# Norms seeded into PSUM by ScalarE, and every second distance row searched in two steps

## The edit

For pairs 0 to 2 of each row, ScalarE writes the halved column norms (`z_half`) into the two banks of PSUM, and TensorE adds six matmuls to what stands there; pair 3 keeps its two `pick` matmuls. Pairs rotate over three bank pairs, and there are three row buffers. Even rows are searched in two steps: VectorE takes the maxima of 64 segments of 64 values and the eight best of them; the row is stored to DRAM; GpSimd fetches the four best segments with four indirect DMAs; VectorE searches those 256 values, and GpSimd works out the node numbers. Odd rows are searched as before. The scaled features now stand in `h1` itself.

```diff
+SEGMENTS = 64
+TWO_STEP = 2
+PICKED = 3
...
+    rows_d = [nc.dram_tensor(f"rows_{x}", (P * SEGMENTS, SEG), F32, kind="Internal").ap() for x in "ab"]
...
+        z_half = region("z_half", 64, [P, N])
+
+        rows = [region(f"rows{m}", o, [P, N]) for m, o in enumerate((0, 16, 80))]
...
+        pair_bank = [4 + 2 * (n % 2) if n < PAIRS else (2, 4, 6)[n % 3] for n in range(len(pairs))]
+        held, pair_before = {}, []
+        for n, bank in enumerate(pair_bank):
+            pair_before.append(held.get(bank))
+            held[bank] = n
+        pair_after = {before: n for n, before in enumerate(pair_before) if before is not None}
+        unheld = [n for n in range(1, len(pairs)) if pair_before[n] is None and pairs[n][1] != PICKED]
+        seeds = [0]
+        for n in range(len(pairs)):
+            if n in pair_after and pairs[pair_after[n]][1] != PICKED:
+                seeds.append(pair_after[n])
+            if n == PAIRS - 1:
+                seeds += unheld
+        seed_no = {n: m for m, n in enumerate(seeds)}
+
+        def pair_banks(n):
+            return psum[:, pair_bank[n]:pair_bank[n] + 2, :].rearrange("p b n -> p (b n)")
+
+        def by_segments(t):
+            return t % 2 == 0
+
+        def whole_before(t):
+            return t // 2
...
+            def store_row(t):
+
+                i, k = divmod(t, K)
+                if i > 0:
+                    sp.wait_ge(cand_in[k // 2], i * NEAR * DMA)
+                for n, q in sorted((pair_no[t, q], q) for q in range(PAIRS)):
+                    sp.wait_ge(pair_free, n + 1)
+                    part = slice(q * 2 * CHUNK, (q + 1) * 2 * CHUNK)
+                    sp.dma_start(rows_d[k // 2].rearrange("(p s) f -> p (s f)", p=P)[:, part],
+                                 rows[t % ROW_SLOTS][:, part]).then_inc(rows_stored[k // 2], DMA)
...
-                pe.wait_ge(pair_free, at + 1)
                 rows_at = slice(t * P, (t + 1) * P)
-                parts = ((pick[:, :], z_norm), (z_hi[:, rows_at], z_hi), (z_hi[:, rows_at], z_lo), (z_lo[:, rows_at], z_hi))
+                parts = [(z_hi[:, rows_at], z_hi), (z_hi[:, rows_at], z_lo), (z_lo[:, rows_at], z_hi)]
+                if q == PICKED:
+                    parts = [(pick[:, :], z_norm)] + parts
+                    if pair_before[at] is not None:
+                        pe.wait_ge(pair_free, pair_before[at] + 1)
+                else:
+                    pe.wait_ge(seeded, seed_no[at] + 1)
                 for m, (lhs, rhs) in enumerate(parts):
                     for b in range(2):
-                        last = nc.tensor.matmul(psum[:, BANK_PAIRS + 2 * (at % 2) + b, :], lhs, cols(rhs, 2 * q + b),
-                                                start=(m == 0), stop=(m == len(parts) - 1))
+                        last = nc.tensor.matmul(psum[:, pair_bank[at] + b, :], lhs, cols(rhs, 2 * q + b),
+                                                start=(m == 0 and q == PICKED), stop=(m == len(parts) - 1),
+                                                skip_group_check=(q != PICKED))
                 last.then_inc(pair_ready, 1)
...
+                c = SECOND_ORDER[k]
+                if c // 2 == PICKED:
+                    nc.scalar.activation(cols(z_norm, c), psum[:, q_bank(k), :], ACT.Copy, scale=-0.5).then_inc(q_split, 1)
+                else:
+                    nc.scalar.activation(cols(z_half, c), psum[:, q_bank(k), :], ACT.Copy, scale=-0.5).then_inc(q_done, 1)
...
+            def seed(t, q):
+
+                n = pair_no[t, q]
+                if pair_before[n] is not None:
+                    wait_apart(act, pair_free, pair_before[n] + 1)
+                nc.scalar.activation(pair_banks(n), z_half[:, q * 2 * CHUNK:(q + 1) * 2 * CHUNK], ACT.Copy).then_inc(seeded, 1)
+
+            def seed_after(t, q):
+                n = pair_after.get(pair_no[t, q])
+                if n in seed_no:
+                    seed(*pairs[n])
+
+            def row_released(t):
+
+                if by_segments(t):
+                    i, k = divmod(t, K)
+                    act.wait_ge(rows_stored[k // 2], (i + 1) * PAIRS * DMA)
+                    act.wait_ge(seg_ready, t // 2 + 1)
+                else:
+                    act.wait_ge(row_free, whole_before(t + 1))
...
+                if t >= ROW_SLOTS:
+                    row_released(t - ROW_SLOTS)
                 for q in range(PAIRS):
                     row_pair(t, q)
-                if k == 1 and i >= 1:
+                    seed_after(t, q)
+                if k == 2 and i >= 1:
...
-            def search(i, before):
-                dve.drain()
-                for k in range(K):
-                    t = i * K + k
-                    wait_apart(dve, pair_free, (t + 1) * PAIRS + 2)
-                    nc.vector.max(top8[:, k, :], rows[:, t % 2, :])
-                    dve.drain()
-                    nc.vector.max_index(idx8[:, k, :], top8[:, k, :], rows[:, t % 2, :]).then_inc(row_free, 1)
-                    if k == 2 and before:
-                        degrees(i - 1)
-                dve.drain()
-                nc.vector.tensor_copy(tiles(near, i), idx8[:, :, 0:NEAR])
+
+
+            def whole_row(t):
+                dve.drain()
+                k = t % K
+                wait_apart(dve, pair_free, (t + 1) * PAIRS)
+                nc.vector.max(top8[:, k, :], rows[t % ROW_SLOTS][:, :])
+                dve.drain()
+                nc.vector.max_index(idx8[:, k, :], top8[:, k, :], rows[t % ROW_SLOTS][:, :]).then_inc(row_free, 1)
+
+            def segments(t):
+
+                i, k = divmod(t, K)
+                dve.drain()
+                wait_apart(dve, pair_free, (t + 1) * PAIRS)
+                nc.vector.tensor_reduce(seg_max, rows[t % ROW_SLOTS][:, :].rearrange("p (s f) -> p s f", s=SEGMENTS),
+                                        AX.X, ALU.max).then_inc(seg_ready, 1)
+                dve.drain()
+                nc.vector.max(seg_top[:, :], seg_max)
+                dve.drain()
+                nc.vector.max_index(seg_idx[:, i % 2, k // 2, :], seg_top[:, :], seg_max).then_inc(seg_found, 1)
+
+            def candidates(t):
+
+                i, k = divmod(t, K)
+                dve.drain()
+                dve.wait_ge(cand_in[k // 2], (i + 1) * NEAR * DMA)
+                if i > 0:
+                    dve.wait_ge(near_found, i)
+                nc.vector.max(top8[:, k, :], cand[k // 2])
+                dve.drain()
+                nc.vector.max_index(idx8[:, k, :], top8[:, k, :], cand[k // 2]).then_inc(pos_found, 1)
+
+            def search(i):
+                segments(i * K)
+                whole_row(i * K + 1)
+                segments(i * K + 2)
+                candidates(i * K)
+                if i > 0:
+                    degrees(i - 1)
+                whole_row(i * K + 3)
+                candidates(i * K + 2)
+                dve.drain()
+                nc.vector.tensor_copy(tiles(near, i)[:, 1:K:2], idx8[:, 1:K:2, 0:NEAR])
                 nc.vector.tensor_scalar(dist_in[:, :, :], top8[:, :, 0:NEAR], -1.0, 0.0, ALU.mult, ALU.max)
...
+            def fetch(t):
+
+                i, k = divmod(t, K)
+                m = k // 2
+                pool.wait_ge(seg_found, t // 2 + 1)
+                nc.gpsimd.tensor_tensor(seg_at[:, m], seg_idx[:, i % 2, m, 0:NEAR], seg_base[:, :], ALU.add).then_inc(seg_placed, 1)
+                pool.wait_ge(rows_stored[m], (i + 1) * PAIRS * DMA)
+                wait_apart(pool, seg_placed, t // 2 + 1)
+                for j in range(NEAR):
+                    nc.gpsimd.indirect_dma_start(
+                        out=cand[m][:, j * SEG:(j + 1) * SEG], out_offset=None, in_=rows_d[m],
+                        in_offset=bass.IndirectOffsetOnAxis(ap=seg_at[:, m, j:j + 1], axis=0)).then_inc(cand_in[m], DMA)
...
+            def number(i):
+
+                pool.wait_ge(pos_found, (i + 1) * TWO_STEP)
+                pos = idx8[:, 0:K:2, 0:NEAR]
+
+                def one_of(v, j):
+                    return v[:, :, j:j + 1].to_broadcast([P, TWO_STEP, NEAR])
+
+                nc.gpsimd.tensor_copy(seg_num[:, :, :], seg_idx[:, i % 2, :, 0:NEAR])
+                pool.drain()
+                nc.gpsimd.tensor_scalar(seg_num[:, :, :], seg_num[:, :, :], float(SEG), None, ALU.mult)
+                pool.drain()
+                nc.gpsimd.tensor_tensor(seg_step[:, :, 1:NEAR], seg_num[:, :, 1:NEAR], seg_num[:, :, 0:NEAR - 1], ALU.subtract)
+                nc.gpsimd.tensor_copy(near_at[:, :, :], pos)
+                pool.drain()
+                nc.gpsimd.tensor_scalar(seg_step[:, :, 1:NEAR], seg_step[:, :, 1:NEAR], -float(SEG), None, ALU.add)
+                nc.gpsimd.tensor_tensor(near_at[:, :, :], near_at[:, :, :], one_of(seg_num, 0), ALU.add)
+                for j in range(1, NEAR):
+                    pool.drain()
+                    nc.gpsimd.tensor_scalar(near_step[:, :, :], pos, float(j * SEG), None, ALU.is_ge)
+                    pool.drain()
```

(149 more changed lines are left out.)

## What the kernel has to compute

```python
z = leaky_relu(_lap_mul(A, x) @ W1 + b1, negative_slope=0.1)
sq = jnp.sum(z * z, axis=-1)
d2 = sq[:, None] + sq[None, :] - 2.0 * (z @ z.T)
S = jnp.exp(-jnp.sqrt(jnp.maximum(d2, 0.0) + 1e-10) / 2.0)
order = jnp.argsort(-S, axis=-1)
ranks = jnp.argsort(order, axis=-1)
S = jnp.where(ranks < 4, S, 0.0)
out = _lap_mul(S + A, x) @ W2 + b2
```

## Baseline

| | |
|---|---|
| time of the profiled execution | 942.59 us |
| span | 940.8 us |
| TensorE busy | 892.4 us (95%) |
| VectorE busy | 716.8 us (76%) |
| ScalarE busy | 387.9 us (41%) |
| GpSimd busy | 219.5 us (23%) |

### Its profile

How to read it: one execution, slowest core, us unless ns; L and a number is a source line. 1 busy time by engine, 2 the same in 40 slices (tenths; PEclk the granted TensorE clock), 3 DMA queues, 4 the chain that set the end, 5 groups by cost and what they waited for, 6 DMA issues and landing times.

```text
span 940.8 us, 8959 instructions
## 1 busy us (share of the span) xinstructions
PE 892.4 (95%) x3266; PEld 591.7 (63%) x3266; DVE 716.8 (76%) x672; ACT 387.9 (41%) x567; POOL 219.5 (23%) x210
## 2 busy tenths in 40 slices
PE   6999999999999879998989999999999999999994
PEld 2545665777777657776767677777777544444442
DVE  6799999999989959997699999999999801111212
ACT  4322133242443557775644545454544103222222
POOL 2100000020110000000010311311302267777773
PEclk9999999999999999999999999999999999999997
DMA  9876656554636777888000222323232679999982
GB/s 331 312 280 236 267 216 253 219 185 179 224 140 220 307 272 270 310 316 286 24 1 0 56 66 58 73 63 66 57 68 56 192 260 354 335 334 370 347 314 61
DMA packets 44396, 187.70 MB, mean 200 GB/s; under 512 B 5568, under 2 KB 14656, under 8 KB 25408
## 3 DMA queue, kind: packets, MB, share of 16 engines
q1 hardware_dynamic: 34240, 174.08, 52.9%
q0 software_dynamic: 4736, 10.49, 3.6%
q10 hardware_dynamic: 5376, 2.56, 0.9%
HBM read 182.91 MB, written 4.19 MB: 199 GB/s over the span
## 4 chain that ended last, share of the span: by engine, by line
DVE 32%; DVEq 22%; POOL 15%; PE 12%; issue 12%; ACT 5%; DMA 1%; ACTq 0%; POOLq 0%
POOL gathered L1104 13%; DVEq L978 12%; DVE acc L772 8%; DVE top L977 7%; DVE idx L979 7%; PE psum L346 4%; DVEq L982 4%; DVE a_lo L778 4%; DVEq L765 3%; ACT a_hi L590 3%; PE psum L367 2%; PE psum L358 2%; PE psum L360 2%; PE psum L384 1%; POOL pow_out L1054 1%
## 5 line engine op out<-in xcount | busy, mean ns | idle before, releaser
L661 ACT ACTIVATE rows<-psum,neg_sq 128x1024 f32<-128x1024 f32 x128 | 142.2, 1117 | 146.5 <-PE psum L462 79.4
L590 ACT ACTIVATE a_hi<-ring 128x2048 fp32r<-128x2048 f32 x64 | 122.1, 1913 | 131.6 <-PE psum L367 72.5
L346 PE MATMUL psum<-ring,feat_c 128*128 128x512 f32 x384 | 167.3, 592 | 0.0
L778 DVE TENSOR_TENSOR a_lo<-ring,a_hi 128x2048 fp32r<-128x2048 f32 x64 | 146.0, 2286 | 11.6 <-ACT a_hi L590 11.3
L977 DVE MAX8 top<-rows 128x8 f32<-128x4096 f32 x32 | 141.3, 4417 | 7.7 <-ACT rows L661 6.3
L979 DVE FIND_INDEX8 idx<-top,rows 128x8 uint32<-128x4096 f32 x32 | 141.4, 4419 | 0.0
L772 DVE TENSOR_TENSOR acc<-acc,ring 128x2048 f32<-128x2048 f32 x56 | 131.2, 2343 | 5.2
L1104 POOL DMA_INDIRECT gathered<-scaled_features,idx_now x128 | 123.9, 968 | 43.9 <-issue 37.6
L346 PE MATMUL psum<-ring,feat_a 128*128 128x512 f32 x288 | 129.0, 600 | 0.0
L346 PEld LDWEIGHTS psum<-ring,feat_c 128*128 128x128 f32 x384 | 72.0, 190 | 86.1 <-issue 85.8
L358 PE MATMUL psum<-a_hi,feat_b_hi 128*128 128x512 f32 x256 | 104.4, 408 | 4.5 <-ACT a_hi L590 2.3
(11 more groups left out here) (110 smaller groups left out, 966.2 us busy)
## 6 DMA issues: line engine op xcount, KB each, us to landing
ring<-in_at SPq DMA_DIRECT2D x148, 1024.0 KB, 5.0
early_tiles<-in_at SPq DMA_DIRECT2D x32, 512.0 KB, 5.0
x_sb<-in_x SPq DMA_DIRECT2D x8, 256.0 KB, 8.3
scaled_features<-feat_c POOLq DMA_DIRECT2D x8, 256.0 KB, 2.8
gathered<-scaled_features,idx_now POOLq DMA_INDIRECT x128, 5.3
out<-out_sb ACTq DMA_DIRECT2D x8, 256.0 KB, 4.7
b_row<-in_b ACTq DMA_DIRECT2D x3, 64.0 KB, 9.7
w<-in_w ACTq DMA_DIRECT2D x2, 64.0 KB, 10.0
```

What stands on the lines that cost most here:

```text
L346: last = nc.tensor.matmul(psum[:, bank, :], feat[:, s * K + k, :], slot(n)[:, k, :], start=(first and k == 0), stop=(final and k == K - 1))
L590: nc.scalar.activation(a_parts2[0][:, m % 2], slot(n), ACT.Copy).then_inc(hi_ready, 1)
L661: nc.scalar.activation(rows[:, t % 2, q * 2 * CHUNK:(q + 1) * 2 * CHUNK], psum[:, BANK_PAIRS + 2 * (at % 2):BANK_PAIRS + 2 * (at % 2) + 2, ...
L778: return nc.vector.tensor_tensor(a_parts2[1][:, m % 2], slot(n), a_parts2[0][:, m % 2].bitcast(F32), ALU.subtract)
```

## Timing with the edit

Slower: a run takes 0.64% more time than it did.

The changed kernel takes 948.82 us (median of 7 runs, 947.43 to 952.57) against 943.02 us before, a ratio of 1.0064 (95% interval 1.0039 to 1.0089): some 6 us slower. The profiled execution took 948.50 us, its span is 946.7 us.

What follows compares the result with a forecast made beforehand. ScalarE was taken to become the bound of the search stretch at 8.4 us a row. The sum was 943 - 25 (search) + 8 (some 3 at the start, about 5 at the end) = 926 us, between 914 and 942.

Steps and rivals of the forecast that it cites:

- Both full engines get lighter: Search stretch: TensorE loses six of 32 search matmuls a row; VectorE's even rows take one 4.4 us reduction, short scans 1.5 us.
- ScalarE becomes the bound at 8.4 us a row, VectorE needs 7.5: Search stretch: ScalarE's seven operations make 7.8 us, with waits 8.4 us a row; VectorE takes 15 us for two rows.
- So 31 rows gain 0.8 us each, 25 us: Search stretch: with ScalarE as the bound, each of 31 rows takes 0.8 us less, 25 us in all.
- 3 us lost at the start: Start of the search: some 3 us given back, as ScalarE makes the first seeds between its last splits.
- 5 us lost at the end: End: about 5 us given back, as GpSimd must number the last candidates before it starts the 128 gathers.
- The way to slower that was named: GpSimd's list per four rows: eighteen small operations over 1 us each fill 37 us, giving 958 us; chance of slower 0.15.

## Review

### Why the prediction was wrong

The forecast was 926 us, 17 us faster, from a sum of busy times: 25 us gained in the search, 8 us given back. The kernel became 6 us slower.

**The main cause.** The change put the scaling of the features behind other work in GpSimd's in-order list, and so closed a ring: TensorE's early products wait for the scaled features, GpSimd scales only after it has fetched the segments of the group's third row, VectorE finds those only after ScalarE has written the rows, and ScalarE waits for TensorE. From the third group on a turn of this ring took 37.7 us for four rows, where the slowest engine that nothing held, VectorE, took 32.3 in the group before. With only the order changed, degrees and scaling ahead of that search and its fetches, the last odd row's scan started 24.1 us earlier and the kernel took 937.3 instead of 948.8 us.

**Step by step.**

- *Both full engines get lighter.* Right. TensorE lost 28.8 us of busy time and VectorE 50.0 us; the full reduction took 4.42 us, as estimated, the four short scans 1.3 us together (0.23, 0.22, 0.43 and 0.42) where 1.5 were estimated.
- *ScalarE becomes the bound at 8.4 us a row, VectorE needs 7.5.* Wrong, but not what made the kernel slower. A seed took 1.03 us, and ScalarE wrote a row in 7.6 us. Where nothing else held them, in rows 4 to 7, VectorE set the pace, at 8.1 us a row, (525.67 - 493.42) / 4: its busy time was priced well, 30.3 us for four rows, but not the 2 us of gaps between its operations. That 8.1 lies near the forecast's 8.4 is luck.
- *So 31 rows gain 0.8 us each, 25 us.* This is the step that failed. It compared how busy the engines are and never followed the scaled features from GpSimd's list to TensorE. From the third group on the rows took 9.4 us, and the stretch shortened by less than 5 us. That the 25 us were there is shown by the kernel with the new order: its last odd row's scan started at 714.5 us after 739.3 in the kernel before, and its groups took 33.5 us, 8.4 a row. The figure is the forecast's, the reason isn't: TensorE, at 31 us of work a group, still waited some 2.5 us in each for the scaled features.
- *The clock.* Not in the forecast at all. TensorE had stood still for 4.3 us in one turn; after it the granted clock was 0.50, that is 1.2 GHz, until it had been busy again, and the early products took 3.75 us instead of 1.9. With useless products in the wait the clock was 1.00 (2.4 GHz) in all turns but the first, a turn fell to 35.4 us and the kernel to 936.3 us. The two gains overlap: with the new order alone the clock in the search was 1.00 as well. Both changes together were not run.
- *3 us lost at the start.* Near: the first search started 3.9 us later in the changed kernel, and 1.5 us later in the kernel with the new order, whose code is the same up to there.
- *5 us lost at the end.* Right in kind, near in size: the first of the 128 gathers started 6.4 us later, 4.9 of them behind the last store of scaled features, where GpSimd now numbers the last candidates. With that numbering alone left out the kernel took 943.65 us, as long as the kernel before. The 4.6 us that the search gained and the 3.9 lost before it nearly cancel, so this term is most of the measured slowdown.
- *The way to slower that was named* was GpSimd's amount of work, eighteen small operations at over 1 us. They took about 0.2 us each, and with the numbering left out of seven groups the time did not move (949.4 us). The right engine, but its order and not its load.

**Why the new order gave 11.6 and not 24 us.** A search that ends earlier starts TensorE's last stage earlier, and with it the loads of that stage. Beside them the last store of scaled features took 10.7 us instead of 2.8, and GpSimd's drain and the gathers behind it waited for it. With those loads held until the store had landed, it took 2.8 us, the first gather started 19.8 us earlier than in the changed kernel instead of 12.6, and the kernel took 931.3 us, 5 us from the forecast. Another 4 us were lost before that store: the new order fetches the last candidates later, and VectorE waited 4.4 us for them. No run took that wait out.

The Trainium skill's page "TensorE: Matmul & The Clock Gate", section "HAM oscillation — how this bites in real kernels", describes a wait that comes back in every tile and makes each tile start at the lower clock; the trace agrees, with a clock of 0.59 on average from 594 to 602 us, and 0.57 from 632 to 640 and from 670 to 678 us, one turn later each. The Trainium skill's page "DMA: Bandwidth & Descriptors", section "Issuing engines are not separate DMA queues", says that transfers from the sync engine and from GpSimd run on the same DMA engines and interleave; the 10.7 us beside the loads, and at most 4.3 us without them, agree.

### What to carry to other kernels

When work is added to an engine that runs a list in order, follow what already stood in that list to its reader: ask whether what another engine waits for has moved behind a wait that depends on that engine. A sum of busy times gives the gain only if no such ring closes; walk once around (who waits for whom, for which group) before trusting it. And an earlier end of one stage starts the next stage's loads earlier: look at what small transfer they will meet.

### What the runs showed of the hardware

GpSimd's drain is not free behind its own DMAs. In the changed kernel the drain before the scaling, in seven of eight groups queued behind four fetches (count, min/median/max ns, first and last start us):

```profile
L1213 POOLq DRAIN  x8: 1192/7098/8598, 515.3 to 754.0; - x8
```

and in the kernel with the new order, where no fetch was under way:

```profile
L1213 POOLq DRAIN  x8: 1226/1232/1532, 509.9 to 733.2; - x8
```

7.1 us against 1.2 us in the median. Not all of that is lost: the drain comes up while the fetches before it are still being worked through. What GpSimd stood idle just before the scaling is 19.2 us in eight groups, against 0.6 us in eight groups with the new order. With a store under way that took 10.7 us the drain before the numbering ended with it. The runs fit a drain that waits until the transfers that GpSimd issued have landed; whether it waits for the landing or for something that ends with it was not tried.
